# A partial sum in DRAM: load, add and store by VectorE, or one adding transfer

**Profile.** How to read it: one execution, slowest core, us unless ns; L and a number is a source line. 1 busy time by engine, 2 the same in 40 slices (tenths; PEclk the granted TensorE clock), 3 DMA queues, 4 the chain that set the end, 5 groups by cost and what they waited for, 6 DMA issues and landing times.

```text
span 4558.3 us, 55025 instructions; the slowest of 8 cores (4520.5 to 4558.3 us)
## 1 busy us (share of the span) xinstructions
PE 4290.8 (94%) x19668; PEld 1895.1 (42%) x19668; DVE 2525.1 (55%) x4168; ACT 617.3 (14%) x887; POOL 490.6 (11%) x851
## 2 busy tenths in 40 slices
PE   4999999999999999999799999999999999899992
PEld 1344444444444444444344443444444443334441
DVE  4666765555555555555465565555555555742225
ACT  0211221111111111111000000000000022312221
POOL 3000000000000000000100111000100100100004
PEclk8899999999999999999999999999999999999996
DMA  8566665555555555555998899898888988876555
GB/s 121 126 126 129 151 132 118 111 104 104 112 104 100 114 103 106 110 105 102 233 239 194 215 221 236 197 210 211 212 189 204 243 181 197 239 177 145 125 99 219
DMA packets 167783, 725.49 MB, mean 159 GB/s; under 512 B 18776, under 2 KB 27232, under 8 KB 148960
## 3 DMA queue, kind: packets, MB, share of 16 engines
q0 software_dynamic: 118512, 443.27, 54.2%
q1 hardware_dynamic: 49008, 278.71, 16.8%
HBM read 916.88 MB, written 170.00 MB: 238 GB/s over the span
## 4 chain that ended last, share of the span: by engine, by line
PE 80%; DMA 8%; DVE 6%; issue 3%; POOL 2%; ACT 1%; DVEq 0%; POOLq 0%; ACTq 0%; SPq 0%
PE pb L472 69%; PE pb L521 9%; DMA raw<-wstream 5%; DMA mv<-xT 1%; DMA mv<-accd 1%; DMA bpairs<-mv 1%; POOL mv L429 1%; POOL mv L431 1%; DVE sums L662 1%; DVE aq L815 1%; DVE aq L806 1%; DVE sums L664 0%; DVE tb L809 0%; DVE tb L798 0%; DVE aq L791 0%
## 5 line engine op out<-in xcount | busy, mean ns | idle before, releaser
L472 PE MATMUL pb<-mv,sums 128*128 128x512 bf16 x12240 | 2788.4, 382 | 114.3 <-DVE mv L674 46.7
L472 PEld LDWEIGHTS pb<-mv,sums 128*128 128x128 bf16 x12240 | 1194.0, 98 | 1613.7 <-issue 256.8
L472 PE MATMUL pb<-mv,raw 128*128 128x512 bf16 x4896 | 1171.4, 383 | 52.0 <-DVE aq L795 46.0
L661 DVE TENSOR_TENSOR sums<-raw 128x512 bf16<-128x512 bf16 (+1 forms) x591 | 255.9, 433 | 1497.7 <-PE pb L472 754.2
L360 POOL DMA_DIRECT2D raw<-wstream x659 | 348.9, 529 | 3973.0 <-PE pb L472 3457.9
L472 PEld LDWEIGHTS pb<-mv,raw 128*128 128x128 bf16 x4896 | 482.0, 99 | 649.4 <-issue 102.1
L600 ACT COPY tb<-pb 128x512 f32<-128x512 f32 x498 | 290.3, 587 | 2985.2 <-PE pb L472 2945.3
L521 PE MATMUL pb<-mv,raw 128*128 128x512 bf16 x1920 | 420.8, 380 | 1.5 <-ACT tb L627 1.4
L664 DVE TENSOR_TENSOR sums<-raw 128x1024 bf16<-128x1024 bf16 (+1 forms) x591 | 416.5, 705 | 0.0
L662 DVE TENSOR_TENSOR sums<-raw 128x1024 bf16<-128x1024 bf16 (+1 forms) x591 | 416.4, 705 | 0.0
L521 PEld LDWEIGHTS pb<-mv,raw 128*128 128x128 bf16 x1920 | 185.6, 98 | 229.1 <-issue 10.4
(11 more groups left out here) (118 smaller groups left out, 1549.2 us busy)
## 6 DMA issues: line engine op xcount, KB each, us to landing
raw<-wstream POOLq DMA_DIRECT2D x557, 512.0 KB, 5.6
accd<-aq SPq DMA_DIRECT2D x80, 1024.0 KB, 6.4
aq<-accd SPq DMA_DIRECT2D x64, 1024.0 KB, 9.5
bpairs<-mv SPq DMA_DIRECT2D x67, 896.0 KB, 5.0
mv<-bpairs POOLq DMA_DIRECT2D x67, 896.0 KB, 12.4
raw<-wstream POOLq DMA_DIRECT2D x89, 640.0 KB, 9.2
aq<-xT SPq DMA_DIRECT2D x16, 1024.0 KB, 9.3
mv<-accd POOLq DMA_DIRECT2D x32, 512.0 KB, 15.3
```

The costliest lines, as they stand in the source:

```text
L472: ins = E.matmul(pb[BANK[name]][:, :], wsrc[:, ii * 128:(ii + 1) * 128], mvb(s, xi), start=(first and ii == 0), stop=(last and ii == nk - 1))
L661: done(tt(sumb(u, nk, 0), rawb(u, nk, 0), rawb(u, nk, 3), ALU.add), ("sum", u, 0))
```

**Timings so far.**

- measured, median of 3: 4557.03 us (4550.01 to 5162.55)
- the profiled execution's own time: 4559.87 us
- its span, slowest core (all: 4520.5 to 4558.3): 4558.3 us
- TensorE busy: 94%
- VectorE busy: 55%
- DMA queue of GpSimd, share of 16 engines: 54.2%
- DMA queue of SyncE, share of 16 engines: 16.8%
- chain that ended last: TensorE, DMA, VectorE: 80%, 8%, 6%
- VectorE float32 addition of 128x512, L811: 692 ns
- issue to landing: accd<-aq, aq<-accd (1 MB each): 6.4 us, 9.5 us
- issue to landing: raw<-wstream of 512 KB: 5.6 us

**Task.**

```python
approx_out = approx_up @ local_approx_output.T
for idx in range(6):
    dterm = exp(log_delta * (idx + 1) - discount_factor[idx])      # with signs and a threshold
    approx_out = approx_out + (dterm * approx_up) @ fuse_weight[:, :, idx].T
ffn_out = silu(x @ ffn_gate_w.T) * (x @ ffn_up_w.T) @ ffn_down_w.T
x = layernorm(x + approx_out + ffn_out)          # width 4096
x = layernorm(x + x @ W_base.T + b_base + lora)  # 8 experts, top 2, rank 16
```

**Change tried.** In visits 16 to 63, the three middle sweeps, VectorE writes the combined result itself to `aq`, with 8 operations in place of 12, and no sum is loaded. GpSimd issues a transfer that adds the result to `accd`, six units after the visit's last one, in the queue of the weights. The first sweep still starts from x and stores, the last one still loads, adds and stores.

```diff
+    add_at = {mps[MP_O[n]]["last"] + NR + 2: n for n in range(OP, NV - OP)}
...
+        def added_by_dma(n):
+
+            return OP <= n < NV - OP
...
             for n in range(NV):
-                E.wait_ge(dve_done, V(("acc", n, 3)))
-                E.dma_start(accd[n % OP], aq[:, (n % 2) * 4 * H:(n % 2 + 1) * 4 * H]).then_inc(
-                    acc_out[n % 2], 16)
-                if n + 2 < NV:
-                    E.wait_ge(acc_out[n % 2], 16 * (n // 2 + 1))
+                if not added_by_dma(n):
+                    E.wait_ge(dve_done, V(("acc", n, 3)))
+                    E.dma_start(accd[n % OP], aq[:, (n % 2) * 4 * H:(n % 2 + 1) * 4 * H]).then_inc(
+                        acc_out[n % 2], 16)
+                if n + 2 < NV and not added_by_dma(n + 2):
+                    if added_by_dma(n):
+                        E.wait_ge(add_out[n % 2], 16 * ((n - OP) // 2 + 1))
+                    else:
+                        E.wait_ge(acc_out[n % 2], 16 * stored(n))
...
                 weights(u)
+                if u in add_at:
+                    n = add_at[u]
+                    E.wait_ge(dve_done, V(("acc", n, 3)))
+                    E.dma_start(accd[n % OP], aq[:, (n % 2) * 4 * H:(n % 2 + 1) * 4 * H],
+                                accum_op=ALU.add).then_inc(add_out[n % 2], 16)
...
+            def post_add(j):
...
                 E.wait_ge(act_done, A(("t", j, "M2")))
                 done(tt(e2, t1, t2, ALU.subtract), key("e2"))
+                E.wait_ge(pe_done, P(("p", u, "M4")))
+                done(tt(t1, t1, bank("M4"), ALU.subtract), key("e1"))
+
+                if n < OP + 2:
+                    E.wait_ge(acc_out[n % 2], 16 * stored(n - 2))
+                else:
+                    E.wait_ge(add_out[n % 2], 16 * ((n - OP) // 2))
+                done(tt(a21, t2, bank("M4"), ALU.subtract), ("rd", j, "M4"))
+                E.wait_ge(act_done, A(("t", j, "M3")))
+                own(key("e2"))
+                done(tt(e2, e2, t3, ALU.add), key("e2b"))
+                E.wait_ge(pe_done, P(("p", u, "M5")))
+                own(key("e1"))
+                done(tt(t1, t1, bank("M5"), ALU.subtract), key("e1b"))
+                done(tt(a12, t3, bank("M5"), ALU.add), ("rd", j, "M5"))
+                E.wait_ge(pe_done, P(("p", u, "M7")))
+                own(key("e1b"))
+                done(tt(a11, t1, bank("M7"), ALU.add), ("rd", j, "M7"))
+                E.wait_ge(pe_done, P(("p", u, "M6")))
+                own(key("e2b"))
+                done(tt(a22, e2, bank("M6"), ALU.subtract), ("acc", n, 3))
```

More of the change, by code:

```diff
@@ L186, in build_once @@
         acc_out = [sem("acc%d_out" % i) for i in range(2)]
+        add_out = [sem("add%d_out" % i) for i in range(2)]
         cen_in = [sem("cen%d_in" % i) for i in range(10)]
@@ L275, in bank_free, with stored @@
                 E.wait_ge(dve_done, V(("rd", j, prod)))
+        def added_by_dma(n):
+            return OP <= n < NV - OP
+        def stored(n):
+            return n // 2 + 1 - (NV - 2 * OP) // 2 * (n >= NV - OP)
         def acc_row(k):
@@ L778, in gate_mul @@
                 done(tt(s[:, pos * H:(pos + 1) * H], tblk(j - 1, k), tblk(j, k), ALU.mult), ("v", f, b))
+            def post_add(j):
+                mp = mps[j]
+                u, n = mp["last"], mp["n"]
+                t1, t2, t3, e2 = (tblk(j, k) for k in range(4))
+                a11, a12, a21, a22 = (ablk(n, b) for b in range(4))
+                bank = lambda name: pb[BANK[name]][:, :]
+                key = lambda name: ("s", j, name)
+                E.wait_ge(act_done, A(("t", j, "M2")))
+                done(tt(e2, t1, t2, ALU.subtract), key("e2"))
+                E.wait_ge(pe_done, P(("p", u, "M4")))
[18 more added lines that the diff above has]
+                done(tt(a22, e2, bank("M6"), ALU.subtract), ("acc", n, 3))
+                dvem.seen[("rd", j, "M6")] = dvem.n
+                dvem.seen[("tfree", j)] = dvem.n
             def post_acc(j):
@@ L789, in post_acc @@
                 done(tt(e2, t1, t2, ALU.subtract), key("e2"))
-                E.wait_ge(acc_in[n % 2], 16 * (n // 2 + 1))
+                E.wait_ge(acc_in[n % 2], 16 * stored(n))
                 done(tt(a21, a21, t2, ALU.add), key("a21"))
@@ L834, in vector @@
                 if u == mp["last"]:
-                    post_acc(un["mp"]) if mp["kind"] == "o" else post(un["mp"])
+                    if mp["kind"] != "o":
+                        post(un["mp"])
+                    elif added_by_dma(mp["n"]):
+                        post_add(un["mp"])
+                    else:
+                        post_acc(un["mp"])
             E.wait_ge(pe_done, P(("mean1", 0)))
```

**Predicted.** TensorE was taken to set the pace in the middle sweeps. From 4557 us, 6 (long M4 waits) and 13 (short bank waits) came off and 7 (later weights) was added: 4545 us, range 4520 to 4625 us.

**Outcome.** Faster: a run takes 0.68% less time than it did.

The changed kernel takes 4524.12 us at the median against 4557.03 us, a ratio of 0.9932 with a 95% interval of 0.9904 to 0.996: about 31 us less. The forecast was 4545 us, with a range of 4520 to 4625 us. In some executions of every kernel all cores of one die (0 to 3, or 4 to 7) ran slower, and every ratio and mean here leaves out such an execution, or such a die.

The account below looks back on a forecast made before the run.

Parts of the forecast that it names:

- Short waits for banks: Turn of a visit, middle sweeps: TensorE's brief waits for VectorE on the later banks mostly go, about 13 us gained.
- The long waits for M4: Turn of a visit: each long TensorE wait for bank M4 loses only one addition, 0.6 us, about 6 us gained.
- The two terms together: Middle sweeps: the gains booked for TensorE's waits on VectorE, 6 us for bank M4 and 13 us for later banks.
- The transfer: Middle sweeps: an add takes the same 5.8 us of DMA time per visit as load and store; 7 us lost.
- I allow 7 us for later weights: Middle sweeps: the added megabyte queues ahead of the next unit's weights; slack absorbs most, 7 us lost.
- The place in the queue of the weights: Middle sweeps: the megabyte stands ahead of the next unit's weights; about 6 us of slack takes up most.
- a wait for the loaded sum: VectorE, middle sweeps: the change removes this wait along with four additions per visit; no separate size given.
- The price of the add: DMA engines, middle sweeps: an add reads two streams and writes one, estimated 5.8 us per visit, like load and store.
- The rival: Add costs three to four plain transfers, weights 2 to 3 us late every visit, near 4680 us; over 2% slower: 0.14.
- The bound of 32.3 us: Middle sweeps: TensorE sets the pace, idle 32.3 of 1,100 us; no gain there can pass that, 0.7% of the kernel.

**Why the prediction was right, and which term was wrong.**

The forecast of 4545 us allowed 4520 to 4625, and 4524.12 us lies in that range; but 12 us less were foreseen and 31 came. Some 9 of the 31 are luck, since the slowest core lagged further behind the mean core before (4558.3 us against 4534.0) than after (4522.6 against 4511.8). The mean core gained 22 us, 25.2 us of it in the three middle sweeps of the down product (visits 16 to 63), less 5.9 in the last sweep.

**The main cause of the measured gain is VectorE's shorter combination at the turn of a visit.** With the 12 operations cut to 8 and nothing else changed (the short chain), the kernel took 0.996 of its time (0.9945 to 0.9974), 18 us less on the slowest core and on the mean core, and the middle sweeps fell from 1074.4 to 1055.0 us. The adding transfer, with the 12 operations kept, took 13 us off the mean core. Both together gave 22 to 25 us, so the two overlap.

**Short waits for banks: right, in kind and nearly in size.** The prediction said that TensorE's many waits of 0.2 to 0.5 us for banks M5, M7 and M6 would mostly go, for 13 us. With the short chain alone they went from 11.1 to 0.3 us of recorded idle time on the mean core.

**The long waits for M4: right that they stay, too much booked for them.** The prediction took one addition, 0.6 us, off each, for 6 us. With the short chain alone the recorded wait fell only from 14.9 to 13.7 us; such waits begin with weights that come late, and VectorE builds the sums of those weights before it combines. The two terms together, 19 us, match the 19.4 us that the middle sweeps lost with the short chain alone, but this match is in part luck: the recorded waits for banks fell by 12 us, and the rest is what a stall does afterwards, at the low clock, which the prediction left out. Before, 30 us of recorded waits stood for 47 us over the matmuls' pace; in the change 15 stood for 22.

**The transfer: wrong sign.** The step that failed is "I allow 7 us for later weights". With the 12 operations kept and only the transfer changed, the mean core took 4515.7 us where it took 4528.3 before. The ratio of the slowest cores, 0.9991 (0.9964 to 1.0017), does not decide it, since 7 us more would still lie in its interval; the middle sweeps do, with 1060.4 us on cores 4 to 7 of its profile where the same cores took 1076.2 before, and 321.3 for 317.0 us in the last sweep. So it gives 16 us there and takes 4 back, where a loss of 7 was booked. Two things were wrong in that term:

- The load that goes was booked by its DMA time only, as if load and store together cost what the add costs. With the short chain and SyncE's store, leaving out the load brings the middle sweeps from 1055.0 to 1034.1 us: the load cost 21 us. With the short chain and no load, putting the add for a plain store costs 17 us (1031.5 to 1048.6). The swap wins by the difference, although the DMA engines are busier: 0.94 against 0.87 from 3000 to 3400 us.
- The place in the queue of the weights, which the prediction feared, costs nothing that shows: a plain store of the same 1 MB took 1031.5 us of middle sweeps in GpSimd's queue and 1033.2 us in SyncE's.

The prediction also counted a wait for the loaded sum as removed. Before, there was next to none: VectorE waited 0.3 us for loads into `aq` from 2,200 to 3,700 us.

**The price of the add: 6.8 us of sixteen engines on core 3 (7.8 on core 5), 5.8 estimated.** The estimate rested on a picture, two streams read and one written, that no trace here shows: the profile's HBM reads fell from 916.88 to 866.54 MB, just the 48 loads, so it counts no read for the adds. The rival, an add of three to four plain transfers that makes weights late in every visit, came near in its price: 6.8 to 7.8 us are 2.6 to 3 plain stores in SyncE's queue (2.6 us each). Its consequence did not come: TensorE's wait for sums of weights fell from 4.3 to 1.3 us. Beside a plain store in the same queue (3.1 to 3.9 us) the add is 1.7 to 2.5 times as dear. The Trainium skill, "Collectives: The Full Stack", section "The bandwidth ceiling: the fold count and why AG ≠ RS ≠ AR", says of the ring of a collective that its reducing transfer is slower because of two source reads, not because of the addition, and gives a ratio of 1.93 to one that copies; the ratio here agrees in kind.

**Not foreseen: the last sweep loses 5.9 us**, 316.1 to 322.0, with its code unchanged. The step from visit 64 to 65 takes 4.3 of it (23.3 to 27.6 us on the mean core). There the last two adds are still running, and SyncE starts the load for visit 64 only when its buffer's add has landed, so adds and loads fall together. The changed kernel, core 3:

```profile
3600.05 0.53 POOL L374 DMA_DIRECT2D raw<-wstream  x1 [5.51 <-PE pb L491]
3600.57 0.92 POOL L424 DMA_DIRECT2D accd<-aq  x1
...
3613.97 0.49 DVE L680 TENSOR_TENSOR sums<-raw 128x640 bf16<-128x640 bf16 x1 [3.00 <-DMA raw<-wstream]
...
3615.85 0.68 DVE L842 TENSOR_TENSOR tb<-tb 128x512 f32<-128x512 f32 x1
...
3618.48 3.74 PE L491 MATMUL pb<-mv,raw 128*128 128x512 bf16 x10 [4.73 <-DVE aq L848]
```

Weights that GpSimd issued at 3600.05 us came so late that VectorE began the combination at 3615.85, and TensorE stood 4.73 us. With a plain store in place of the add, the last sweep is at 315.4 us (cores 4 to 7; 317.0 before). Not all of the 5.9 us is shown to be the adds': with the short chain, no add, and store and load put off, the last sweep took 320.0 us as well, though its step from visit 64 to 65 took 25.0.

**The bound of 32.3 us was not one.** It counted TensorE's idle time in three windows of core 3, 1,100 us in all. But a matmul at half the clock counts as busy: against the pace of TensorE without a wait, 1.511 us for each of the 680 pairs of weight tiles or 1027 us, the mean core lost 47 us before. The change gained 25.2 us in the middle, below the bound; with plain stores the gain there reached 40 to 45 us.

**What stays open:** why one add in order costs less than a load and a store beside the weights. Putting off store and load to the moment of the add gave 1052.7 us in place of 1055.0, within the spread of the cores.

**What to carry to other kernels.**

An adding transfer is a way to shorten the engine that frees PSUM banks at a turn, not a way to spare DMA time: count it at two and a half to three plain stores, and look at which waits the dropped operations stand in front of. When a transfer is removed, its worth is not its busy time on the DMA engines but what it does to the latest of the streams beside it; a run with the transfer simply left out prices that in one try. Look also at the seam where the new scheme meets the old: here the last sweep took back up to 5.9 of 25.2 us.

**What the runs showed of the hardware.**

- An idle time of 4 us of TensorE costs more than itself. In the changed kernel, core 3, eight matmuls of 128x512 behind a wait of 1.86 us took 1.89 us at a granted clock of 1.00 (2.4 GHz). The next eight, behind a wait of 3.98 us, took 3.57 us at 0.50 (1.2 GHz), and TensorE counts as busy in all of that time. The windows of both (length, then busy time of PE, PEld, DVE, ACT, POOL, then the granted clock, the DMA share, GB/s):

```profile
2790.60:2792.50 1.90, 1.86 (x8) 0.71 (x8) 1.09 (x2) 0.00 (x0) 0.00 (x0) 1.00 1.08 138
2796.50:2800.00 3.50, 3.50 (x9) 1.29 (x10) 3.50 (x7) 0.00 (x0) 0.00 (x0) 0.50 1.01 241
```

  The Trainium skill, "TensorE: Matmul & The Clock Gate", section "HAM oscillation — how this bites in real kernels", describes matmuls that start at the low clock behind each wait for a transfer; this trace agrees.
- A plain 1 MB store from SBUF took an estimated 3.1 to 3.9 us of the sixteen engines in GpSimd's queue and 2.6 us in SyncE's, an adding one 6.8 to 7.8 us. The times from issue to landing tell this badly: 10.1, 8.8 and 12.6 us.
